# Attention in a four-layer block: PV in pairs of quads, joined key and value weights, moved jobs

**Trace summary.** One profiled execution on the slowest core, in us unless ns is written; L12 is line 12 of the kernel. 1 busy time (PEld: TensorE's weight loads), 2 busy tenths in 40 slices (PEclk: granted clock), 3 DMA queues, 4 the chain that ended last, 5 costly groups with the idle time before them and its releaser, 6 DMA issues.

```text
span 3546.0 us, 51595 instructions
## 1 busy us (share of the span) xinstructions
PE 3269.8 (92%) x19120; PEld 1317.5 (37%) x19120; DVE 2841.6 (80%) x5080; ACT 2363.7 (67%) x4539; POOL 148.4 (4%) x402
## 2 busy tenths in 40 slices
PE   7977999999999999999999999999956999999996
PEld 3543333333333333333333333333323333333334
DVE  4247988888888888888888888899746799999945
ACT  2321777777777777777777777777840577777782
POOL 3400000000000000000000000000000000000000
PEclk7565999999999999999999999999976799999997
DMA  0013222222222212122222222111013000010000
GB/s 21 1 33 55 44 42 44 42 46 42 44 39 38 43 33 36 31 44 42 44 41 46 42 44 41 21 27 27 13 37 93 18 16 22 16 22 16 16 2 12
DMA packets 92817, 118.30 MB, mean 33 GB/s; under 512 B 18291, under 2 KB 52595, under 8 KB 91926
## 3 DMA queue, kind: packets, MB, share of 16 engines
q1 hardware_dynamic: 92566, 115.00, 16.5%
HBM read 82.97 MB, written 31.99 MB: 32 GB/s over the span
## 4 chain that ended last, share of the span: by engine, by line
PE 84%; DVE 8%; ACT 3%; DMA 3%; SPq 1%; issue 1%; POOL 0%; DVEq 0%; ACTq 0%
PE ps L1163 28%; PE ps L1131 21%; PE ps L1147 20%; PE ps L1097 4%; DVE row_max L1524 4%; PE ps L1008 2%; ACT big L911 2%; SPq L459 1%; DMA kst<-parts_k 1%; PE ps L1085 1%; PE ps L996 1%; PE ps L1028 1%; PE ps L1102 1%; ACT ob L852 1%; DVE parts L1575 1%
## 5 line engine op out<-in xcount | busy, mean ns | idle before, releaser
L1524 DVE TENSOR_REDUCE row_max<-ps 128x1 f32<-128x512 f32 x4096 | 2547.1, 683 | 315.4 <-PE ps L1131 265.2
L911 ACT ACTIVATE big<-ps 128x512 f32<-128x512 f32 x4096 | 2122.0, 601 | 559.9 <-PE ps L1147 552.6
L1131 PE MATMUL ps<-kst,qst 51*128 51x512 f32 (+1 forms) x4096 | 1533.0, 462 | 61.2 <-DMA kst<-parts_k 55.8
L1147 PE MATMUL ps<-qst,kst 51*128 51x512 f32 (+1 forms) x4096 | 1290.6, 430 | 84.4 <-DVE parts L1575 40.6
L1163 PE MATMUL ps<-big,vst 128*17 128x512 f32 x8192 | 1088.9, 604 | 11.2 <-ACT big L911 11.2
L1147 PEld LDWEIGHTS ps<-qst,kst 51*128 51x128 f32 (+1 forms) x4096 | 681.3, 186 | 992.1 <-DVE row_max L1524 602.1
L1131 PEld LDWEIGHTS ps<-kst,qst 51*128 51x128 f32 (+1 forms) x4096 | 698.7, 190 | 460.6 <-ACT big L911 313.7
L1163 PEld LDWEIGHTS ps<-big,vst 128*17 128x17 f32 x8192 | 135.9, 95 | 271.4 <-ACT big L911 142.6
L819 ACT ACTIVATE ob<-ps 12x512 f32<-12x512 f32 x64 | 37.7, 589 | 152.7 <-PE ps L1118 152.7
L670 POOL TENSOR_TENSOR max_parts<-neg_max,zeros 128x16 bf16<-128x16 f32 x64 | 13.9, 217 | 2965.3 <-DVE neg_max L1529 2844.1
L1462 DVE TENSOR_REDUCE big<-ps 128x4 f32<-128x512 f32 x64 | 41.2, 686 | 117.7 <-PE ps L997 117.7
(11 more groups left out here) (177 smaller groups left out, 1216.5 us busy)
## 6 DMA issues: line engine op xcount, KB each, us to landing
qst<-parts_q SPq DMA_DIRECT2D x288, 128.0 KB
kst<-parts_k SPq DMA_DIRECT2D x176, 128.0 KB, 4.9
parts_q<-parts SPq DMA_DIRECT2D x28, 512.0 KB, 2.8
parts_k<-parts SPq DMA_DIRECT2D x20, 512.0 KB, 2.7
qst<-parts_q SPq DMA_DIRECT2D x128, 64.0 KB
parts_k<-big SPq DMA_DIRECT2D x8, 512.0 KB, 7.3
qst<-nothing SPq DMA_DIRECT2D x128, 24.0 KB
qst<-rows_sent SPq DMA_DIRECT2D x128, 24.0 KB
```

What stands on the lines that cost most here:

```text
L911: act.activation(probs[:, n % 8, :], turn_bank(TURN_OF["score", n]), ACT.Exp, scale=float(dims[kind]) ** -0.5).then_inc(S["exp_done"], 1)
L1131: pe.matmul(turn_bank(TURN_OF["max", j]), qst[rows_at, q0:q0 + P], kst[rows_at, k0:k0 + BLK], start=True, stop=True).then_inc(S["tile_read ...
L1147: pe.matmul(turn_bank(TURN_OF["score", n]), kst[rows_at, k0:k0 + P], qst[rows_at, q0:q0 + BLK], start=True, stop=True).then_inc(S["st_read ...
L1524: dve.tensor_reduce(row_max[:, g % 2, to:to + 1], turn_bank(TURN_OF["max", j]), AX.X, ALU.max) \
```

**Old kernel.**

| what | value |
|---|---|
| time, median of 3 runs | 3551.74 us (3547.9 to 3562.28) |
| profiled execution: its time, its span | 3547.82 us, 3546.0 us |
| busy: PE, DVE, ACT, POOL | 3269.8 (92%), 2841.6 (80%), 2363.7 (67%), 148.4 us (4%) |
| chain that ended last | PE 84%, DVE 8%, ACT 3%, DMA 3% |
| exp (L911), 4096 of them | mean 601 ns, 2122.0 us |
| row maxima (L1524), 4096 of them | mean 683 ns, 2547.1 us |
| row maxima in the rotary layer, 3000 to 3048 us | 72 tiles in 48 us |
| row maxima in the cells, 1482 to 1488 and 1494 to 1500 us | 11 and 7 tiles in 6 us each |

**Task.**

```python
for c in range(6):                      # layer 2: cells
    q = ew[c, 0] * (nodes[in_q] @ We[eq] + be[eq])
    k = ew[c, 1] * (nodes[in_k] @ We[ek] + be[ek])
    v = ew[c, 2] * (nodes[in_v] @ We[ev] + be[ev])
    nodes[c] = act_w[c] * mha(q @ Wq[c], k @ Wk[c], v @ Wv[c]) @ Wo[c] + q
# layer 3: q, k, v = x @ w + b; q, k rotated; softmax(q k^T / sqrt(8)) v; @ wo + b
# mha: softmax over all 2048 keys, per head
```

**Patch.**

- PV: in every fourth step two quads behind each other, instead of one in every second; exp has 12 buffers instead of eight.
- Keys and values of a cell: the two weight matrices are multiplied once per cell (jobs wt and wc), and each block is projected once (k, v) instead of twice (k1, k2, v1, v2).
- Jobs stand in other steps; nearly all in a step that has the two PV quads, directly behind them.
- The low parts of split operands in the cells: GpSimd subtracts instead of VectorE, from a copy that ScalarE makes; the first query projection's bias and scale go from VectorE to ScalarE.

```diff
-ROWS_STEP = 23
+ROWS_STEP, FOLD_STEP = 24, 6
+KEPT = 12
-                self.jobs[i, 3] = ("fold", node, b)
+                self.jobs[i, FOLD_STEP] = ("fold", node, b)
...
-            self.jobs[0, 7] = ("turn",) + self.block_before
-            self.jobs[0, 13] = ("out",) + self.block_before
+            self.jobs[0, 14] = ("turn",) + self.block_before
+            self.jobs[0, 18] = ("out",) + self.block_before
         if self.block_after[0] < NODES:
-            self.jobs[0, 5] = ("q1",) + self.block_after
-            self.jobs[0, 9] = ("q2",) + self.block_after
-        if c + 1 < NODES:
-            self.jobs[0, 11] = ("k1", c + 1, b)
-            self.jobs[0, 15] = ("k2", c + 1, b)
+            self.jobs[0, 2] = ("q1",) + self.block_after
+            self.jobs[0, 10] = ("q2",) + self.block_after
+        if b == 0 and c + 1 < NODES:
+            self.jobs[0, 22] = ("wt", c + 1, 0)
+            self.jobs[0, 30] = ("wc", c + 1, 0)
...
+        if c + 1 < NODES and b < NBLK - 1:
+            self.jobs[1, 10] = ("k", c + 1, b + (b > 0))
+        if c + 1 < NODES and b == 0:
+            self.jobs[1, 14] = ("k", c + 1, 1)
         if c == 0 and b or 1 <= c < NODES - 1:
-            self.jobs[1, 9] = ("v1", c + 1, b - (c == 0))
-            self.jobs[1, 15] = ("v2", c + 1, b - (c == 0))
+            self.jobs[1, 18] = ("v", c + 1, b - (c == 0))
...
-                            need(act, S["pv_done"], n // 4 - 1)
-                        act.activation(probs[:, n % 8, :], turn_bank(TURN_OF["score", n]), ACT.Exp,
+                            need(act, S["pv_done"], (n - KEPT) // 4 + 1)
+                        act.activation(probs[:, n % KEPT, :], turn_bank(TURN_OF["score", n]), ACT.Exp,
...
-                    if s % 2 == 1 and (s > 1 or g not in (0, ROT_GROUP)):
-                        pv_quad(kind, n // 4 - 1)
+                    if s % 4 == 2 and (s > 2 or g not in (0, ROT_GROUP)):
+                        pv_quad(kind, n // 4 - 3)
+                        pv_quad(kind, n // 4 - 2)
...
+        def join_weights(node, bank):
+
+            for i, (w, e) in enumerate(((w_k, "ek"), (w_v, "ev"))):
+                at, be = i * (D + 1), BE + NODE[node][e]
+                pe.matmul(bank[:, at:at + D], edges_turned[:, i * D:(i + 1) * D], w[:, 1, :], start=True, stop=True)
+                last = pe.matmul(bank[:, at + D:at + D + 1], w[:, 1, :], col[:, be:be + 1], start=True, stop=True)
+            return last
...
-                        if name == "k2":
-                            wait_read(pe, JOB[x, (0, 11)])
-                            project(w_k[:, 1, :], t_tmp[:, :], job)
...
+                        if name == "k":
                             at = node_col(NODE[node]["k"], b)
-                            project(w_k[:, 0, :], nodes[:, at:at + BLK], job)
+                            project(joined[:, node % 2, 0, 0:D], nodes[:, at:at + BLK], job)
...
-        def low_part(job, high):
-
-            dve.wait_ge(S["high_ready"], high)
-            dve.tensor_tensor(parts[:, 1, :], job_bank(job), parts[:, 0, :], ALU.subtract) \
-                .then_inc(S["job_read_dve"], 1)
...
+        def low_part(whole, split):
+            pool.wait_ge(S["high_ready"], split + 1)
+            pool.tensor_tensor(parts[:, 1, :], whole, parts[:, 0, :], ALU.subtract).then_inc(S["parts_ready"], 1)
```

More of the change, by code:

```diff
@@ L268, in count_ends @@
         name = x.jobs[at][0]
-        engine = "dve" if name in ("fold", "out", "k2", "q2") or name == "q1" else "act"
+        engine = "dve" if name in ("fold", "out") or x.kind == "rot" and name in ("q1", "q2") else "act"
         read[engine] += 1
         ends[n] = (engine, read[engine])
-        if name in ("k2", "q2"):
+        if name in ("k", "q2"):
             splits[n] = len(splits)
@@ L332, in build_program @@
     o_chan = ob[:, 1536:2048]
-    prep_edges = [ob[:, b * BLK:(b + 1) * BLK] for b in range(NBLK)]
+    edges_turned = ob[:, 3 * BLK:3 * BLK + 2 * D]
+    joined = sb("joined", [P, 2, 2, D + 1], F32)
     t_tmp = sb("t_tmp", [P, BLK], F32)
@@ L587, in _ @@
                     sp.wait_ge(S["pads_ready"], ROT_PADS)
-                splits = [x.at["q2", 0]] + [x.at["k2", b] for b in range(NBLK)]
+                splits = [x.at["q2", 0]] + [x.at["k" if kind == "nas" else "k2", b] for b in range(NBLK)]
                 for i, n in enumerate(splits):
@@ L610, in next_queries, with next_keys @@
                         sp.wait_ge(queries_in[(g - ago) % 2], queries_count(g - ago))
[L611 to L614, removed]
+                sp.wait_ge(S["parts_ready"], SPLIT[jobs["q2"]] + 1)
                 send_parts("q", SPLIT[jobs["q2"]])
+            def next_keys(node, b, split):
+                sp.wait_ge(S["nas_k_in"], KEYS_IN["nas"] * (2 + NBLK * (node - 1) + b))
+                sp.wait_ge(S["parts_ready"], split + 1)
+                send_parts("k", split)
+                stage_keys("nas", node, b * KEYS, 0)
             for i in range(x.groups):
@@ L622, in _ @@
                         k_weights(c + 1)
+                        v_weights(c + 1)
                     if i == 0:
                         load(w_o[:, c % 2, :], A["Wo"][c], "o_weights_in")
-                    if i == 1 and c + 1 < NODES:
-                        v_weights(c + 1)
                 if kind == "nas" and b == 2 and i == 1 and c + 1 < NODES:
@@ L634, in _ @@
                     next_queries(g + 3)
[L635 to L639, removed]
+                for s in range(STEPS):
+                    name, node, of = x.jobs.get((i, s), (None, None, None))
+                    if name == "k":
+                        next_keys(node, of, SPLIT[JOB[x, (i, s)]])
                 if (i, ROWS_STEP) in x.jobs:
@@ L753, in _ @@
             for i in range(x.groups):
[L754 to L757, removed]
+                for s in range(STEPS):
+                    name = x.jobs.get((i, s), (None,))[0]
+                    if name not in ("q2", "k"):
+                        continue
+                    job = JOB[x, (i, s)]
+                    if x.kind == "rot":
+                        rot_total(job, SPLIT[job])
+                    low_part(rot_sum if x.kind == "rot" else t_tmp[:, :], SPLIT[job])
                 if (i, ROWS_STEP) in x.jobs:
@@ L831, in rot_high, with whole_part @@
-        def rot_high(split):
-            act.wait_ge(S["rot_sum_done"], split - rot_split0 + 1)
+            if node is None:
+                act.activation(o_chan, job_bank(job), ACT.Copy).then_inc(S["job_read_act"], 1)
+            else:
+                act.activation(o_chan, job_bank(job), ACT.Identity, bias=joined[:, node % 2, 1, D:D + 1]) \
+                    .then_inc(S["job_read_act"], 1)
+        def whole_part(job, bias=None):
+            split = SPLIT[job]
+            act.wait_ge(S["job_full"], job + 1)
+            need(act, S["parts_ready"], split)
+            if bias is None:
+                act.activation(t_tmp[:, :], job_bank(job), ACT.Copy).then_inc(S["job_read_act"], 1)
+            else:
+                act.activation(t_tmp[:, :], job_bank(job), ACT.Identity, bias=bias).then_inc(S["job_read_act"], 1)
@@ L834, in rot_high, with high_part @@
+        def high_part(job, whole):
+            split = SPLIT[job]
+            if whole is rot_sum:
+                act.wait_ge(S["rot_sum_done"], split - rot_split0 + 1)
+            else:
+                wait_read(act, job)
             need(act, S["parts_sent"], 16 * split)
-            act.activation(parts[:, 0, :].bitcast(F32R), rot_sum, ACT.Copy).then_inc(S["rot_high_ready"], 1)
-        def edge(e, job):
+            act.activation(parts[:, 0, :].bitcast(F32R), whole, ACT.Copy).then_inc(S["high_ready"], 1)
@@ L839, in edge, with first_edge @@
+        def first_edge(node, b, job):
             act.wait_ge(S["job_full"], job + 1)
[L840 to L844, removed]
+            at = node_col(node, b)
+            act.activation(nodes[:, at:at + BLK], job_bank(job), ACT.Identity, bias=col[:, EB + node:EB + node + 1],
+                           scale=col[:, EW + 3 * node:EW + 3 * node + 1]).then_inc(S["job_read_act"], 1)
@@ L845, in cell_values, with joined_copy @@
+        def joined_copy(node, bank):
+            for i in range(2):
+                gate = EW + 3 * node + 1 + i
+                last = act.activation(joined[:, node % 2, i, :], bank[:, i * (D + 1):(i + 1) * (D + 1)], ACT.Copy,
+                                      scale=col[:, gate:gate + 1])
+            return last
+        def cell_values(node, b, job):
             act.wait_ge(S["job_full"], job + 1)
-            act.activation(v_nas[:, par, QT * b:QT * (b + 1), :, 0:NAS_DIM],
+            act.activation(v_nas[:, node % 2, QT * b:QT * (b + 1), :, 0:NAS_DIM],
@@ L865, in _ @@
                         bank = ps[:, n % 4, :]
[L866 to L874, removed]
+                    if name == "wt":
```

(132 more changed lines are left out.)

86 lines of the change are left out of this document (32 added, 54 removed).

**Forecast.** Between jobs the kernel was taken to run at VectorE's pace, with TensorE only just keeping up. Cells +135 us and rotary groups +80 us made +215, cut to +180: 3730 us predicted, range 3540 to 3800.

**Effect.** Slower: a run takes 7.7% more time than it did.

The changed kernel takes 3826.38 us (median of 4 runs, 3819.45 to 3836.17) against 3553.82 us before: 1.077 times the time before, 95% interval 1.0745 to 1.0795.

What follows compares the result with a forecast made beforehand.

Steps and rivals of the forecast that it cites:

- The mechanism: Plain stretches: a second quad lengthens the gap by about 0.86 us, and VectorE starves about 0.7 us per four steps.
- The plain period: Four steps without a job, between pairs of PV quads: 5.85 us instead of 5.16 us.
- The jobs: Cells, work mostly right behind the pair: some 7.5 us for eight jobs in a block of two groups.
- The cells' number: Cell blocks go from 95.4 to 101 us; over 24 blocks, taken as 5.6 us each, +135 us.
- The group of the rotary layer: Rotary layer: a group takes about 42.7 us, read from 72 tiles in 48 us, and becomes 46.8 plus 1 for jobs.
- The discount: Whole kernel: the summed loss of +215 us taken as +180, as some of the bursts may be absorbed.
- The full sum: Whole kernel: cells +135 us and rotary groups +80 us, together +215 us.
- The other side: Back-to-back quads and spread jobs remove stalls, the ring hides the pair: block about 91 us, kernel 3446 us; chance of faster 0.2.
- the rotary term: Rotary layer: 16 groups at 5 us more each, +80 us.

**Why the direction was right and the size too small.**

The main cause of the measured loss is the pairing of the PV quads. With the quads put back singly and everything else of the change kept, the kernel took 3424.45 us (0.9654 of before); with the pairing alone put into the kernel before it took 3805.53 us (1.0723). The loss has two parts: VectorE starves behind each pair, and TensorE's granted clock falls, which by the estimate below is the larger part. The remaining parts (joined weights, fewer and moved jobs, low parts on GpSimd) are together a gain of 3.5%; which of them brings it was not tried.

- **The mechanism held.** The prediction said that a second quad behind the first lengthens the time in which TensorE makes no maximum tiles, that the ring of seven banks has no slack to cover it, and that VectorE starves. The second quad does add the forecast 0.86 us (a pair takes 1.91, one quad 1.05). After the change VectorE runs eight tiles and then waits 0.53 us in each plain period of four steps (one without a job), and the period grew from 5.16 to 5.41 us.
- **The step that failed is the clock, which the sum put at nothing.** It had no term for TensorE's granted clock, which fell from 0.933 to 0.878 over the kernel, and in the middle of the rotary layer from 1.00 to 0.83. There +80 us was predicted and 832 - 697 = +134 measured. Filler matmuls of zero weights between the pairs brought that layer's clock to 0.95 and its time to 759 us, so at least 73 of the 134 us are the clock's. An estimate, which puts every stretch between two pairs at the median length that such stretches have at a granted clock of 1.00, gives the clock about 100 of the 134 us in the rotary layer, about 70 of the 136 in the cells, and so well over half of the whole loss. That the pairing brings the lower clock is shown: with single quads the rotary layer ran at 0.94, with the pairing alone at 0.81. By what it does so is open; the traces show that between two pairs TensorE made 16 matmuls in some 3.6 us with waits for ring banks among them, where before a quad came every 2.58 us. The Trainium skill, "TensorE: Matmul & The Clock Gate", section "A second HAM failure mode: psum-queue depth-cycling", tells of a kernel that cycles through PSUM banks, whose TensorE "micro-idles" between groups of matmuls so often that the clock swings between its two levels. The swings here (0.83 in the mean) agree with it in kind; but the kernel before cycles through the same banks at 1.00, and the profile counts TensorE as busy 98% of the time in both, so no run here shows that such idle moments are the cause.
- **The plain period was put too long** (5.85 us predicted). 15 tiles in 9.65 us were read as VectorE's limit of 0.643 us. Behind a gap it reduces eight tiles in 4.87 us, that is (4.87 - 0.68) / 7 = 0.60 us for each further one, and ScalarE makes exps at (3.54 - 0.60) / 6 = 0.49 us each, where the prediction took the 0.60 us of a single one. VectorE so caught up on part of the gap; before, the ring had paced it. The trace of the kernel before had both paces already, behind short waits (timelines of DVE and of ACT): four tiles in 2.48 us are 0.60 for each further one, four exps in 2.06 us 0.49.

```profile
1478.13 2.48 DVE L1524 TENSOR_REDUCE row_max<-ps 128x1 f32<-128x512 f32 x4 [0.25 <-PE ps L1131]
1483.31 2.06 ACT L911 ACTIVATE big<-ps 128x512 f32<-128x512 f32 x4 [0.52 <-PE ps L1147]
```

- **The jobs were put too cheap** (7.5 us per block of two groups). A block took 2400 / 24 = 100.0 us; less 16 plain periods of 5.41 that leaves 13.4 us, of which about 3 are the lower clock by the same estimate. Most of the rest of the difference is the place behind the pair: with the jobs moved between the pairs and the query projections early enough the cells fell from 2400 to 2276 us, which leaves 8.3 us a block. The prediction had said that jobs behind the pair lengthen the gap, but gave them no more than they cost in the middle.
- **The cells' number was right by luck**: +135 us was predicted and 2400 - 2264 = +136 measured, because the overlong plain period made up for the cheap jobs and the missing clock.
- **The group of the rotary layer was read a little short**: one of the window's 72 reductions is another one than a maximum tile; by the layer's length a group took 697 / 16 = 43.6 us before, not 42.7.
- **The discount was wrong.** The full sum was +215 us and was cut to +180 because some gaps "may be absorbed". The plain periods did absorb some (0.25 us of growth instead of 0.69), but the clock took back more. The measured +273 us lies above the full sum by about what the rotary term was short, and 26 us above the upper end of the range, 3800 us.
- **The other side did not come.** The prediction's rival was that the spread jobs and back-to-back quads would win (3446 us). The gain was there, but without the pairs: with single quads and all else of the change 3424 us was measured.

How the 400 us that pairing costs on top of the other parts divide can only be estimated: by the stretches at a granted clock of 1.00, about 140 are the lower clock and the rest longer stretches, plain ones (384 x 0.25 = about 96 us in the cells) and those with jobs behind the pair. What property of the filler lifts the clock is open as well.

**What to carry to other kernels.**

Where several engines drain one short ring of buffers, a burst on the producer that feeds none of them must fit into what the ring holds; grouping like work to save switches can cost more than the switches, here, by the estimate, in the granted clock even more than in the starved consumer. Work that must be done on the producer belongs in the middle between such bursts, not behind them, as long as what waits for its result still gets it in time. Before trusting an engine's steady pace as its limit, look at its pace directly behind a gap.

**What the runs showed of the hardware that was not expected.**

TensorE's busy share did not tell its clock: 492 of 500 us busy at a granted clock of 1.00 before, 392 of 400 us at 0.83 after. A pair of quads took 1.91 us at the full level and up to 3.6 us at the lower one. Adding about 0.6 us of matmuls to nearly every stretch of four steps made the kernel 102 us faster (3826.38 to 3724.14 us).
